# Causal, gated and positional attention: turned probabilities become the weights of the product with V

## What was changed

V was the stationary operand (128 rows by 64 or 32 columns) and the turned probabilities (128 columns) moved. Now the turned probabilities are stationary (128 by 128) and V moves (64 or 32 columns), so the sums come out with tokens on the rows. The lift by ScalarE, the transposes back by TensorE and their semaphores go; VectorE waits for the last sums themselves. The sliding-window attention is a function of its own and stays as it was.

```diff
@@ attention
-    per = P // dv
-    sumw = heads // per * P
-    lifted = c.take(sumw)
...
     def O(j):
 
-        if sumw <= 512:
-            return c.ps[:, 6 + j % 2, 0:sumw]
-        assert narrow
-        b = 2 if j % 2 == 0 else 6
-        return c.ps[:, b:b + 2, :].rearrange("p b n -> p (b n)")[:, 0:sumw]
+        return c.ps[:, 6 + j % 2, 0:heads * dv]
...
-                o = O(j)[h % per * dv:(h % per + 1) * dv, h // per * P:(h // per + 1) * P]
+                o = O(j)[:, h * dv:(h + 1) * dv]
                 for t in range(a, b):
-                    last = pe.matmul(o, v(h, t), turned[n % 4][0:rows(t), (t - a) * P:(t - a + 1) * P],
+                    last = pe.matmul(o, turned[n % 4][0:rows(t), (t - a) * P:(t - a + 1) * P], v(h, t),
                                      start=(t == t0), stop=(t == t1 - 1))
                 last.then_inc(summed.sem, 1)
-
-            def turn_back(j):
-                pe.wait_ge(*lift(j + 1))
-                for g in range(heads // per):
-                    last = pe.transpose(O(j)[:, g * P:(g + 1) * P], lifted[:, g * P:(g + 1) * P], c.W("ident"))
-                last.then_inc(back.sem, 1)
...
-                if units[u][1] == 2 and units[u][0]:
-                    turn_back(units[u][0] - 1)
             for n in of[-1]:
                 times_v(n)
-            turn_back(NT - 1)
...
-            def lift_sums(j):
-                act.wait_ge(*summed(of[(j + 1) * heads - 1][-1] + 1))
-                if j:
-                    act.wait_ge(*back(j))
-                nc.scalar.activation(lifted, O(j), ACT.Copy).then_inc(lift.sem, 1)
...
-                if h == 1 and j:
-                    lift_sums(j - 1)
...
             def end_tile(j):
-                dve.wait_ge(*back(j + 1))
+                dve.wait_ge(*summed(of[(j + 1) * heads - 1][-1] + 1))
```

More of the change, by code:

```diff
@@ L995, in attention @@
     n_u, n_c = len(units), len(chunks)
-    scored, biased, expd, tready, copy_a, copy_v, summed, normed, linear, lift, back = c.sems(
+    scored, biased, expd, tready, copy_a, copy_v, summed, normed, linear = c.sems(
         "attention", scored=n_u, biased=n_u, exp=n_u, turned=n_c, copied_act=(n_c + 1) // 2, copied_dve=n_c // 2,
-        summed=n_c, normed=NT, linear=n_u if pos else 0, lifted=NT, turned_back=NT)
+        summed=n_c, normed=NT, linear=n_u if pos else 0)
     def cols(j):
@@ L1149, in _ @@
                     copy(act, n)
-            lift_sums(NT - 1)
         @block.vector
```

## The computation

```python
# causal: 8 heads, D = 64, k and v gathered from a table
sim = jnp.einsum('bihd,bjhd->bhij', q, k)
attn = jax.nn.softmax(jnp.where(causal, sim, neg), axis=-1)
out = jnp.einsum('bhij,bjhd->bhid', attn, v)
...
# gated and positional: 8 heads, hd = 8
patch_score = jax.nn.softmax(jnp.einsum('bhnd,bhmd->bhnm', q, k) * scale, axis=-1)
pos_score = jax.nn.softmax((rel @ Wpos.T + bpos).transpose(2, 0, 1), axis=-1)
attn = (1.0 - g) * patch_score + g * pos_score[None]
attn = attn / attn.sum(axis=-1, keepdims=True)
out = jnp.einsum('bhnm,bhmd->bhnd', attn, v)
```

## Baseline

| | |
|---|---|
| time, median of 3 | 5766.08 us (5766.06 to 5771.64) |
| profiled execution | 5772.05 us, span 5770.3 us |
| PE busy | 3466.8 us (60%) |
| DVE busy | 3535.6 us (61%) |
| ACT busy | 2671.1 us (46%) |
| POOL busy | 3155.7 us (55%) |
| mean granted TensorE clock | 0.747 of full |

### Profiler output for the unedited kernel

The page is one execution under the profiler, slowest core; times in us unless marked ns, Lnnn a source line. Parts: engine busy times, 40 slices in busy tenths (PEclk is TensorE's granted clock), DMA queues, the critical chain, the costliest instruction groups (busy, mean ns, idle before and its releaser), DMA issues. The chain is left out here.

```text
span 5770.3 us, 60315 instructions
## 1 busy us (share of the span) xinstructions
PE 3466.8 (60%) x17880; PEld 2292.1 (40%) x17880; DVE 3535.6 (61%) x10499; ACT 2671.1 (46%) x6578; POOL 3155.7 (55%) x3076
## 2 busy tenths in 40 slices
PE   5504520524868404596871168787586796976868
PEld 3202210212545303254450055545363665564646
DVE  5796788742464796634649873464666535467565
ACT  2223432433546323354653285465666432556454
POOL 0077777777777776777777677777777000000000
PEclk9755755665879655667885596788797887988989
DMA  1011111111111111111111111111111000000000
GB/s 69 2 51 48 44 51 53 42 48 51 51 51 52 51 49 41 45 47 51 52 49 50 50 49 48 51 51 51 49 51 50 3 1 1 1 6 1 1 2 2
DMA packets 102806, 218.71 MB, mean 38 GB/s; under 512 B 52304, under 2 KB 52304, under 8 KB 102224
## 3 DMA queue, kind: packets, MB, share of 16 engines
q0 software_dynamic: 98304, 201.52, 13.3%
q1 hardware_dynamic: 4176, 13.32, 0.6%
HBM read 213.90 MB, written 0.75 MB: 37 GB/s over the span
## 5 line engine op out<-in xcount | busy, mean ns | idle before, releaser
L293 POOL DMA_INDIRECT fetched<-in_table_dram,rows x3072 | 3155.5, 1027 | 1317.5 <-issue 931.1
L320 ACT ACTIVATE fetched<-fetched,row_weights 128x128 f32<-128x128 f32 x3072 | 940.2, 390 | 541.7 <-DMA fetched<-in_table_dram,rows 518.7
L1181 DVE TENSOR_REDUCE arena<-psum 128x1 f32<-128x735 f32 (+5 forms) x384 | 295.2, 770 | 513.1 <-PE psum L1043 347.7
L1055 PE MATMUL psum<-weights,arena 128*128 128x128 f32 x2400 | 391.6, 298 | 342.3 <-ACT arena L1137 206.2
L346 DVE TENSOR_TENSOR fetched<-fetched 128x1024 f32<-128x1024 f32 (+2 forms) x576 | 446.7, 776 | 181.3 <-ACT fetched L320 172.2
L1137 ACT ACTIVATE arena<-psum,arena 128x735 f32<-128x735 f32 (+5 forms) x384 | 287.9, 750 | 485.5 <-DVE arena L1181 485.0
L1055 PEld LDWEIGHTS psum<-weights,arena 128*128 128x128 f32 x2400 | 291.7, 156 | 418.0 <-issue 239.7
L482 PE MATMUL psum<-conv_weight,arena 128*128 128x64 f32 x384 | 82.9, 421 | 498.2 <-DMA arena<-in_x_dram 498.2
L531 PE MATMUL psum<-weights,normed 128*64 128x128 f32 x264 | 64.2, 416 | 472.8 <-DVEq L220 277.8
L1068 PE MATMUL psum<-arena 128*32 128x128 f32 (+1 forms) x2304 | 290.5, 277 | 0.4 <-ACT arena L1108 0.4
L482 PEld LDWEIGHTS psum<-conv_weight,arena 128*128 128x128 f32 x384 | 82.2, 333 | 503.0 <-issue 503.0
(11 more groups left out here) (315 smaller groups left out, 7631.4 us busy)
## 6 DMA issues: line engine op xcount, KB each, us to landing
fetched<-in_table_dram,rows POOLq DMA_INDIRECT x3072
weights<-in_weights_dram SPq DMA_DIRECT2D x1, 7665.5 KB, 24.5
arena<-in_raw_dram SPq DMA_DIRECT2D x1, 1668.0 KB, 6.8
arena<-in_x_dram SPq DMA_DIRECT2D x4, 392.0 KB
arena<-in_dist_dram SPq DMA_DIRECT2D x2, 687.5 KB, 4.2
out_dram<-hidden SPq DMA_DIRECT2D x4, 160.0 KB
out_dram<-hidden SPq DMA_DIRECT2D x4, 23.8 KB
```

The costliest lines, as they stand in the source:

```text
L293: pool.indirect_dma_start(self.rows[s][:, k, :], None, table, bass.IndirectOffsetOnAxis(ap=c.idx[:, b % RING, n:n + 1], axis=0)).then_inc( ...
L320: last = nc.scalar.activation(r[:, k, :], r[:, k, :], ACT.Copy, scale=c.wgt[:, b % RING, n:n + 1])
L1055: last = pe.transpose(c.ps[0:rows(t), 4 + n % 2, (t - a) * P:(t - a + 1) * P], probs[u % 2][:, (t - t0) * P:(t - t0) * P + rows(t)], c.W(" ...
L1181: nc.vector.tensor_reduce(nb[:, u:u + 1], src, AX.X, ALU.max, negate=True).then_inc(biased.sem, 1)
```

## A guess before measuring

GpSimd's indirect DMAs bound the kernel up to about 4470 us, TensorE the gated stage after; product 5 + 5, turning back and waits 5 + 6 + 8, given as 5 + 5 + 6 + 8 = 24, less 2: 5744 us, range 5712 to 5800.

## Timing with the edit

New time over old: 1.0771, so slower.

The change made the kernel slower: 6212.72 us against 5768.86 us, a ratio of 1.0771 (95% interval 1.0746 to 1.0796), 444 us.

The account below looks back on a forecast made before the run.

Parts of the forecast that it names:

- its rival: TensorE's clock: three gated and positional tail stages fall to 0.83, some 350 us takes a sixth longer, about 5800 us; slower 0.27.
- the product with V gets no cheaper: Gated stage: twelve instructions take 1.50 us, twelve with 128x128 weights 1.45 us; at most 0.05 us a unit comes back.
- the sum that gave 5744 us: Last 1300 us: 5 + 5 + 6 + 8 = 24 us, less 2 us for overlap, 22 us off.
- GpSimd's gathers set the pace up to 4470 us: Up to about 4470 us GpSimd's indirect DMAs set the pace; savings of six of ten attentions are mostly absorbed.
- the stretch that counts: The last 1300 us: one causal, one positional and two gated attentions, 24 tiles of queries, where the change can count.
- the turning back and the waits around it: Tail attentions: 0.4 us for each of 12 gated tiles, 1 us for 6 causal, 1.3 us for 6 positional.
- where I had 0.05: Product with V: at most 0.05 us a unit back, 5 us over 96 gated units, as little in causal ones.

## Review

### Why the prediction was wrong: the clock, which was only its rival

**The main cause.** The kernel went from 5768.86 to 6212.72 us because TensorE was granted its lower clock, 1.2 GHz, for nearly the whole of its attention stages: 0.50 of full in nine of the ten and 0.64 in the other, where it had been 0.72 to 0.99. V has 64 or 32 columns; as the moving operand it lets little move behind each load of 128 columns of turned probabilities, where 128 columns had moved behind each load of V. With each V moved several times over, 128 columns in all and the loads unchanged, the kernel took 5678.53 us, and the clock was 0.91 to 0.99 in the last causal stage, the second positional and the last gated ones. So the few moving columns cost 534 us, and the new order with the clock kept gains 92.

**Where it acts.** From first transpose to last product the last gated stage took 204.9 us in place of 135.8, the second positional one 180.1 in place of 135.7 and the last causal one 195.8 in place of 137.8. With the causal stages alone left narrow the kernel took 5875.08 us: they carry 197 of the 534 us.

**That busy is not enough.** In the last gated stage TensorE was busy for 207.06 of 210 us and stayed at 0.50. In one gated stage the same code rose to 1.00 (161 instructions in 20 us), fell to 0.50 at 5722 us (96 instructions) after a wait of 0.91 us, and never rose again in that stage. The Trainium skill, "TensorE: Matmul & The Clock Gate", section "What's actually happening", says that the clock is set by how busy the engine has been of late. By the profile's busy share that doesn't hold here; the measurement decides. The trace of the kernel before already held such a stretch: in its last causal stage TensorE was busy for 20.00 of 20 us, from 4640 to 4660, at a clock of 0.50.

What raised the clock was more moving columns, of V or of other work: with 16 bf16 products of 256 columns (and their loads) added to each gated and positional unit, the clock was 0.96 to 1.00 in those stages, and the last took 192.7 us in place of 204.9, with 1708 instructions in place of 955. What lowered it was fewer: in the old operand order, with 32 tokens moved in place of 128 and the sums of the rest left out, the first positional stage went from 0.89 to 0.55, the second from 0.93 to 0.67, and the first and last gated ones from 0.96 and 0.99 to 0.83 and 0.89. In the gated ones TensorE also waited more, so they don't show the columns alone.

Two things stay open. Whether the loads of 128 columns have a part of their own in keeping the clock down was not separated. And moving columns are not the whole rule: with 128 columns moved in both, the last causal stage had 0.83 with loads of 64 columns of V and 0.91 with loads of 128.

Point by point:

- That the product with V gets no cheaper, since loading the weights sets its pace: right at full clock. Twelve instructions took 1.42 us in the changed kernel and 1.50 us before. But the sum that gave 5744 us took this price for the whole kernel and put the clock at nothing. At the lower clock the twelve took 2.61 us.
- That the way to a slower kernel is the clock, at 0.83 in three late stages, 5800 us, with a chance of 0.27 for slower: the right mechanism, and the step that failed, in weight and in size. The 0.83 came from a stretch of another stage, with 13 instructions in 10 us and idle time between them; it was not a bound for a stage that is full of loads. The clock went to 0.50, and in nine of ten attentions, causal ones included, which I had left out of the rival. That made 444 us where the rival had some 34. The rival's sum was also a little low: at 0.83 of the clock work takes a fifth longer and not a sixth.
- That GpSimd's gathers set the pace up to 4470 us, so that what the attentions save there is mostly absorbed: right for small gains, wrong for losses. With 128 columns moved, TensorE was busy some 15 and 20 us less in the first two causal stages, and they took 159.5 and 163.7 us against 160.3 and 165.7. In the changed kernel the first positional stage began 60 us late, and the first gated one 101 us late. GpSimd's waits for VectorE to free a slot rose from 103.3 to 289.2 us, since VectorE adds the fetched rows between the units of the very stages that grew long; with 128 columns moved they were 91.4. And the last gathered rows of before were added at 4504.5 us while the second gated attention ran to 4557 us: the engines were already behind GpSimd there, so the stretch that counts began earlier than I had put it. The rest of GpSimd's idle time was not all its own issue either: it waited once for 283.1 us at its start, for the weights of the rows from VectorE, in every kernel alike (281.7 in the changed one).
- That the change gains 22 us, by the turning back and the waits around it: too small, and the forecast of a gain held only with the clock kept. Then the change gained 92 us. 53 of them lie in the last four attentions (causal 137.8 to 117.2 us, positional 135.7 to 123.8, gated 136.0 to 125.5 and 135.8 to 125.8) and 34 ahead of them. Part is the turning back and its waits (VectorE waited 107.7 us for it over 60 tiles). Part is pace: in the gated stage the product with V starts 0.66 to 0.68 us behind the transposes in place of 0.75 to 0.78, and two units take 5.08 us in place of 5.29, 0.1 us a unit where I had 0.05. In the causal stage part is the clock, 0.91 against 0.83. These parts were not run apart.

### What to carry to other kernels

Before swapping the operands of a product on TensorE, compare not only the longer of load and move, which may be equal, but how much moves. Here, with loads of 128 columns and 32 or 64 moving, the clock settled at 1.2 GHz, and TensorE's instructions took nearly twice as long (2.61 us against 1.42 for a product). If a load of 128 columns is paid for anyway, the narrow operand can be moved several times over, into PSUM columns that are written anew later or that nothing reads. That cost 0.08 us a product here (1.50 against 1.42 us) and turned a change of +444 us into one of -92. A drop of the granted clock in the slices, with unchanged busy time on the other engines and untouched instructions that take longer (the transposes went from 391.6 to 603.6 us), is the sign to look for.

### What the runs showed of the hardware that was not expected

- A stage can stay at 0.50 of the clock with TensorE busy, by the profile, without a break: 20.00 of 20 us in each of nine windows in a row, 180 us of the last gated stage.
- The same code can hold either level for long. With 64 columns moved, one gated stage ran at 0.98 and took 124 us, the next at 0.60 and 183 us. Both began at 0.50 after the same wait, and the second rose to full clock only at about 6050 us, with no break in TensorE's work.
- More work can take less time: 16 more products a unit (1.91 us) brought the last gated stage from 204.9 to 192.7 us. Where the changed kernel had had full clock for part of a stage, they made it longer, 190.6 against 172.8 us.
